# The edge stage of a graph layer woven into its dense stage

**Profile.** How to read it: one execution, slowest core, us unless ns; L and a number is a source line. 1 busy time by engine, 2 the same in 40 slices (tenths; PEclk the granted TensorE clock), 3 DMA queues, 4 the chain that set the end, 5 groups by cost and what they waited for, 6 DMA issues and landing times.

```text
span 1908.8 us, 37347 instructions
## 1 busy us (share of the span) xinstructions
PE 1776.9 (93%) x9120; PEld 1476.0 (77%) x9120; DVE 1537.5 (81%) x4113; ACT 1350.0 (71%) x2195; POOL 1119.8 (59%) x1309
## 2 busy tenths in 40 slices
PE   3899999999999999999999999998898888888886
PEld 2688888888888888888888888886777777777775
DVE  3888888888888888888888888887787777777776
ACT  2578878888888888888888888886655555555553
POOL 0455555555555555555555555532777777777773
PEclk9899999999999999999999999999999999999998
DMA  4377777777777777777777777776766566666562
GB/s 137 111 242 251 237 246 249 238 249 241 240 250 239 246 250 236 248 245 240 250 238 244 252 236 245 248 239 239 212 184 188 182 182 184 183 184 181 184 184 90
DMA packets 150840, 416.35 MB, mean 218 GB/s; under 512 B 48131, under 2 KB 48756, under 8 KB 150798
## 3 DMA queue, kind: packets, MB, share of 16 engines
q1 hardware_dynamic: 102126, 312.24, 48.1%
q0 software_dynamic: 48672, 103.63, 19.5%
HBM read 186.59 MB, written 233.41 MB: 220 GB/s over the span
## 4 chain that ended last, share of the span: by engine, by line
PE 75%; issue 11%; POOL 8%; DMA 2%; DVE 1%; ACT 1%; POOLq 1%; SPq 0%; ACTq 0%; DVEq 0%
PE pL L1031 10%; PE pL L1032 10%; PE pL L1035 10%; PE pR L1035 10%; PE pR L1032 10%; PE pR L1031 10%; PE pT L1075 5%; PE pS L1075 5%; POOL result L483 3%; PE pS L1114 3%; POOL sums L447 2%; POOL src_rows L447 2%; POOL x_rows L447 1%; DMA result<-out_rows,node_idx 1%; DMA z_src<-in_L_gnn_W_r 1%
## 5 line engine op out<-in xcount | busy, mean ns | idle before, releaser
L429 POOL DMA_INDIRECT dense_edges<-rec_stage x501 | 606.2, 1210 | 286.1 <-issue 188.9
L912 ACT ACTIVATE z_rows<-x_rows,xst_rs_nm 128x511 f32<-128x511 f32 x392 | 298.2, 808 | 157.9 <-DVE xst_rs_nm L613 157.9
L912 ACT ACTIVATE out_rows<-y_rows,yst_rs_nm 128x512 f32<-128x512 f32 x494 | 373.3, 805 | 5.0 <-DMA result<-out_rows 3.7
L1031 PE MATMUL pL<-ws_hi,z_T_hi 128*128 128x512 f32 x784 | 318.3, 406 | 0.0
L1031 PE MATMUL pR<-ws_hi,z_T_hi 128*128 128x512 f32 x784 | 317.4, 405 | 0.0
L1032 PE MATMUL pL<-ws_lo,z_T_hi 128*128 128x512 f32 x784 | 310.0, 395 | 0.0
L1032 PE MATMUL pR<-ws_lo,z_T_hi 128*128 128x512 f32 x784 | 309.5, 395 | 0.0
L637 DVE BATCH_NORM_STATS2 yst_bn<-y_rows 128x6 f32<-128x512 f32 x392 | 270.5, 690 | 6.7
L642 DVE BATCH_NORM_STATS2 xst_bn<-x_rows 128x6 f32<-128x512 f32 x392 | 264.0, 674 | 9.0 <-issue 8.9
L909 ACT ACTIVATE yst_sd<-yst_mv,eps 128x2 f32<-128x2 f32 x247 | 72.4, 293 | 222.5 <-DVE yst_mv L622 222.5
L1035 PE MATMUL pL<-ws_hi,z_T_lo 128*128 128x512 f32 x784 | 214.9, 395 | 0.0
(11 more groups left out here) (138 smaller groups left out, 3738.2 us busy)
## 6 DMA issues: line engine op xcount, KB each, us to landing
pass_b_sums<-sums SPq DMA_DIRECT2D x196, 514.0 KB, 5.4
x_rows<-in_x SPq DMA_DIRECT2D x196, 512.0 KB
result<-out_rows SPq DMA_DIRECT2D x196, 512.0 KB, 5.3
dense_edges<-rec_stage POOLq DMA_INDIRECT x501, 4.4
edge_idx<-dense_edges SPq DMA_DIRECT2D x102, 1.5 KB, 2.5
src_rows<-in_x,edge_idx POOLq DMA_INDIRECT x102, 3.5
x_rows<-in_x,edge_idx POOLq DMA_INDIRECT x102, 3.8
sums<-pass_b_sums,edge_idx POOLq DMA_INDIRECT x102, 3.7
```

Of the source, the lines that this page charges most:

```text
L429: pool.indirect_dma_start(out=dense[:, :], out_offset=bass.IndirectOffsetOnAxis(ap=STG[:, u, j, 3:4], axis=0), in_=STG[:, u, j, 0:3], in_o ...
L912: return a.activation(to, rows, ACT.Identity, bias=st[4][:, slot, t:t + 1], scale=st[3][:, slot, t:t + 1])
L1031: m_.matmul(bank, chunk(hi, k), w_hi[:, k, :], start=start and k == 0, stop=False)
```

**Starting point.**

| | before |
|---|---|
| median of 3 runs | 1912.04 us |
| profiled execution | 1911.18 us |
| span of its profile | 1908.8 us |
| mean granted TensorE clock | 0.979 of full speed |
| TensorE (PE) busy | 1776.9 us, 93% |
| VectorE (DVE) busy | 1537.5 us, 81% |
| ScalarE (ACT) busy | 1350.0 us, 71% |
| GpSimd (POOL) busy | 1119.8 us, 59% |
| memory traffic | 416.35 MB, mean 218 GB/s |

**Task.**

```python
# x: 50000 x 512 f32; 62500 edges sorted by dst: one self loop per node and 12500 more
h = layer_norm(x) * gamma + beta
summed = segment_sum(h[src], dst)
cnt = segment_sum(ones, dst)
out = (summed / maximum(cnt, 1)) @ W_l.T + b_l + h @ W_r.T
x = layernorm(x + relu(out) + x)
```

**Modification.** Both stages run in one loop of rounds. A round has two dense steps and the work of one window at a time, spread over the engines' orders with a lag: the window's list is loaded in round w + 4, its rows are gathered in w + 5, its differences summed and multiplied in w + 6, its rows totalled in w + 7, and written out in w + 8. There are 98 rounds with dense work and 111 with the last windows. A gather of `sums` waits only for the dense steps up to 2w + 8. The list is scattered in the order of the destinations, 32 blocks per 6 rounds, so that early windows are ready early; for this the record fields are transposed on TensorE in the setup. Each window is handled alone: eight small matmuls each time, no differences on VectorE, and its small per-row operations no longer cover two windows. Of PSUM, the transposed rows have two banks in place of four, and the windows have one bank for the summed differences (`PU`) and one for the product (`PA`). The sums have three slots in place of two in the dense steps.

```diff
-        PT2, PS2, PL2, PR2 = (two_banks(n) for n in ("pT", "pS", "pL", "pR"))
-        ZT2, PZ2 = (PT2, PS2), (PL2, PR2)
+        ZT, PL2, PR2, A2 = (two_banks(n) for n in ("pT", "pL", "pR", "pA"))
+        PZ2 = (PL2, PR2)
+        PU, PA = PS
...
+FIRST, LOOP_FROM, LOOP_TO = -3, 16, 94
+def run_rounds(eng, last, body):
+    loops = max(LOOP_TO - LOOP_FROM, 0) // BODY
+    for at in range(FIRST, LOOP_FROM):
+        body(at, None)
+    with eng.Fori(0, loops) as reg:
+        for u in range(BODY):
+            body(LOOP_FROM + u, reg)
+    for at in range(LOOP_FROM + BODY * loops, last):
+        body(at, None)
...
 # TensorE
                 if n.exists():
-                    if n.plus(-2).exists():
-                        pe.wait_ge(b_lo, n.plus(-2).times(1, 1))
+                    if s.exists():
+                        pe.wait_ge(b_lo, s.times(1, 1))
...
+            def summed_differences(w):
+                pe.wait_ge(a_sel, w.times(1, 1))
+                pe.wait_ge(a_zg, w.times(1, 1))
+                pe.wait_ge(a_zd, w.times(1, 1))
+                for k in range(KC):
+                    m_.matmul(chunk(PU, k), chunk(ZG[:, w.slot(2), :], k), SEL[:, :], start=True, stop=False)
+                    last = m_.matmul(chunk(PU, k), chunk(ZD[:, w.slot(2), :], k), SEL[:, :], start=False, stop=True)
+                last.then_inc(a_U, 1)
...
+            def one_round(q, reg):
+                w5, w6 = window_of(q, reg, 5), window_of(q, reg, 6)
+                first, second = steps_of(q, reg)
+                step_b(first)
+                if w6.exists():
+                    summed_differences(w6)
+                step_b(second)
+                if w6.exists():
+                    window_product(w6)
+                if w5.exists():
+                    dst_columns(w5)
             def fast():
-                run_steps(pe, NG, 5, 3, step_b)
-                pe.wait_ge(b_lo, NG)
-                pe.wait_ge(b_y, NG)
-                run_steps(pe, NA, 5, 2, step_a)
+                run_rounds(pe, LAST, one_round)
...
 # VectorE: the window's parts at four places of each dense step
+                step_b(first, sources_scaled, None, selected, counts_inverted)
+                step_b(second, next_source_stats, low_parts_of_window, totals, window_ends)
...
 # ScalarE: after the copy, after the high part, after the roots, after the output rows
+                step_b(first, nothing, sources, root_of_window, out_of_window)
+                step_b(second, high_part, nothing, wide_dst, root_of_sources)
...
 # GpSimd
+            def one_round(q, reg):
+                first, second = steps_of(q, reg)
+                if first.exists():
+                    copied_stats(first)
+                if window_of(q, reg, 5).exists():
+                    gather_window(window_of(q, reg, 5))
+                if second.exists():
+                    copied_stats(second)
+                scatter(q, reg)
+                if window_of(q, reg, 8).exists():
+                    scatter_out(window_of(q, reg, 8))
```

More of the change, by code:

```diff
@@ L34 @@
 UNROLL = 6
+BODY = 6
 WINDOW = 128
@@ L66, in turn @@
             return m * (self.at // n) + k
[L67 to L81, removed]
+        return self.reg * (m * (self.per // n)) + (m * (self.at // n) + k)
+def run_rounds(eng, last, body):
[7 more added lines that the diff above has]
+        body(at, None)
 def gnn_kernel(nc, x, src, dst, w_l, b_l, w_r, gamma, beta, out):
@@ L95, in gnn_kernel @@
     MORE = max(E - N, 0)
[L96 to L101, removed]
+    NW = max(-(-MORE // STRIDE), 1)
+    ROWS = NW * STRIDE + WINDOW
+    QB = C // P
+    ROUNDS = NG // 2
+    LAST = max(ROUNDS + 2, NW + 9)
+    PER_BODY = -(-C * BODY // LOOP_TO)
+    QUOTA = [PER_BODY * (u + 1) // BODY - PER_BODY * u // BODY for u in range(BODY)]
+    CPAD = PER_BODY * -(-C // PER_BODY)
+    PER_BLOCK = P * N // E
     SUMW = D + 4
@@ L104, in gnn_kernel, with blocks_for, ready_step @@
     SROWS = LANES * -(-(N + LANES) // LANES)
-    DIFFS = KC // 2 * LANES
     STATW = D + 2
-    assert C <= D
+    assert C <= D and C % P == 0 and NG % 2 == 0 and P * N % E == 0
+    def blocks_for(w):
+        return min(-(-(STRIDE * w + WINDOW + MARGIN) // (P - PER_BLOCK)), C)
+    def ready_step(w):
+        return min(2 * w + 8, NG - 1)
+    for w in range(NW):
+        assert blocks_for(w) <= PER_BODY * (w + 4) // BODY or blocks_for(w) == C and w + 4 >= LOOP_TO
+        assert PER_BLOCK * blocks_for(w) + MARGIN < GROUP * (ready_step(w) + 1) or ready_step(w) == NG - 1
+        assert PER_BLOCK * blocks_for(w) + MARGIN < N - GROUP or ready_step(w) == NG - 1
     dense = nc.dram_tensor("dense_edges", (ROWS, 3), i32, kind="Internal").ap()
@@ L145, in stats, with window_stats @@
                     sb(name + "_sd", [LANES, 2, PAIR]), both[:, :, :, 0], both[:, :, :, 1], both, slots)
[L147 to L152, removed]
+        xs, ys = stats("xst", UNROLL), stats("yst")
+        def window_stats(name):
+            both = sb(name + "_rs_nm", [LANES, 2, 2])
+            return (sb(name + "_bn", [LANES, 2, 6]), sb(name + "_mv", [LANES, 2, 2]), sb(name + "_sd", [LANES, 2]),
+                    both[:, :, 0], both[:, :, 1])
+        gs, ya = window_stats("gst"), window_stats("yat")
+        NB = sb("src_minus_rs", [LANES, 2])
+        IDX = sb("edge_idx", [LANES, 3, 3], i32)
+        NID = sb("node_idx", [LANES, BODY], i32)
+        DCF = sb("dst_f", [LANES, 2])
+        CNT, RC = sb("count", [LANES, 2]), sb("rcount", [LANES, 2])
+        slot_far = sb("slot_far", [LANES, 1])
         lane_no = sb("lane_no", [LANES, 1])
         earlier = sb("earlier", [LANES, LANES])
[L156 to L161, removed]
+        lists = [b[0:P, i, 0:C] for b in (YA, OA, ZG) for i in range(2)]
+        lists += [T[0:P, 2, i, 0:C] for i in range(PAIR)]
+        e_d, e_s, e_next, e_run, e_prev, e_no = (b.bitcast(i32) for b in lists[0:6])
+        f_a, f_b = lists[6:8]
+        f_v, f_nl = (TA[0:P, i, 0:C] for i in range(2))
+        late = sb("late", [P, QB], i32)
         v_sum = sb("v_sum", [P, 1])
@@ L193, in gnn_kernel @@
         b_st = [sem(f"b_out_stored{i}") for i in range(2)]
-        b_ts = [sem(f"b_sums_stored{i}") for i in range(2)]
+        b_ts = [sem(f"b_sums_stored{i}") for i in range(3)]
         b_bn, b_var, b_sd, b_rs, b_nm = (sem("b_x_" + n) for n in ("bn", "var", "sd", "rs", "nm"))
         b_zn, b_T, b_hi, b_lo, b_z = (sem("b_" + n) for n in ("z_rows", "z_T_psum", "hi", "lo", "product"))
-        b_stat = sem("b_stats_negated")
+        b_stat = sem("b_stats_copied")
         b_t, b_y, b_ybn, b_yvar, b_ysd, b_yrs, b_ynm, b_out = (
@@ L236, in node_rows, with window_rows, steps_of, window_of @@
             return rows.rearrange("(p t) d -> p t d", t=PAIR)
[L238 to L254, removed]
+        def window_rows(w):
+            if w.reg is None:
+                return dense[w.at * STRIDE:w.at * STRIDE + WINDOW, :]
+            return dense[bass.ds(w.times(STRIDE, 0), WINDOW), :]
+        def steps_of(q, reg):
+            return [Step(2 * q + h, NG, 2 * BODY, reg) for h in range(2)]
+        def window_of(q, reg, lag):
+            return Step(q - lag, NW, BODY, reg)
+        def rows_stored(eng, stores, w):
+            need = Step(ready_step(w.at) if w.reg is None else 2 * w.at + 8, NG, 2 * BODY, w.reg)
+            for d in range(len(stores)):
+                one = need.plus(-d)
+                wait_alone(eng, stores[one.slot(len(stores))], one.turn(len(stores), 16, 16))
+        def blocks_before(q):
+            return PER_BODY * (q // BODY) + sum(QUOTA[:q % BODY])
         def wait_alone(eng, semaphore, value):
@@ L333, in b_store @@
                 sp.dma_start(node_rows(out, s), O[:, s.slot(2), :, :]).then_inc(b_st[s.slot(2)], 16)
[L335 to L352, removed]
-                    sp.wait_ge(s_tail, 16)
[L354 to L362, removed]
+            def a_load(w, q, reg):
+                if w.reg is None and w.at == 0:
+                    sp.wait_ge(s_tail, 16)
+                    for u in range(3):
+                        sp.wait_ge(b_sc[u], 16 * QUOTA[u])
+                done = Step(q - 1, LOOP_TO, BODY, reg)
+                if done.exists():
+                    u = done.slot(BODY)
+                    wait_alone(sp, b_sc[u], done.turn(BODY, 16 * QUOTA[u], 16 * QUOTA[u]))
+                if w.plus(-3).exists():
+                    wait_alone(sp, a_gg[w.plus(-3).slot(2)], w.plus(-3).turn(2, 16, 16))
+                    wait_alone(sp, a_gx[w.slot(3)], w.turn(3, 16))
+                    wait_alone(sp, a_gt[w.slot(3)], w.turn(3, 16))
+                    wait_alone(sp, a_wide, w.plus(-3).times(1, 1))
+                    wait_alone(sp, a_prep, w.plus(-3).times(1, 1))
+                sp.dma_start(IDX[:, w.slot(3), :], window_rows(w)).then_inc(a_idx[w.slot(3)], 16)
@@ L364, in fast @@
+            def one_round(q, reg):
+                for h, s in enumerate(steps_of(q, reg)):
```

(200 more changed lines are left out.)

517 lines of the change are left out of this document (198 added, 319 removed).

**Outcome.** The edit cost 6.3% of the run time.

The changed kernel takes 2032.8 us (median of 4 runs, 2029.74 to 2035.61), against 1912.22 us for the kernel before in the same comparison (4 runs, 1911.33 to 1915.09). The ratio is 1.0627, with a 95% interval from 1.0608 to 1.0646: slower by 6.3%.

What follows compares the result with a forecast made beforehand. TensorE was taken as the bound, with the change filling idle time: setup 63 us, six windowless rounds 78, 92 full rounds 1628, tail 83, making 1852; 10 us for waits gave 1862 us, range 1838 to 1902.

Steps and rivals of the forecast that it cites:

- TensorE's work in a round: In the full woven rounds: two dense steps at 6.47 us and one window at 4.75 us, 17.7 us a round.
- VectorE close behind but not over: In a full round VectorE has dense work 11.0 us, window work 4.3 and small operations about 1: 16.3 of 17.7 us.
- The allowance for waits: In the woven rounds: VectorE's delays reach TensorE sooner with one pair of transposed-row banks; 0.1 us a round, 10 in all.
- The head and the tail: Before and after full rounds: setup about 63 us, six windowless rounds 78; about ten window-only rounds at 7.5, plus drain, 83.
- The way to the other side: In full rounds: VectorE's and ScalarE's fixed orders delay TensorE over 0.7 us, rounds 18.4 us or more; slower, chance 0.10.

**Why the prediction was wrong.**

The prediction was 1862 us, in a range from 1838 to 1902 us, with a chance of 0.87 for faster. Measured were 2032.8 us.

**The main cause.** Two waits that the change itself brought in hold up the rounds, and neither is a lack of engine time. One, in most rounds: the load of each window's small edge list stands so late in SyncE's order that list, gather of the source rows, VectorE's statistics of them, the dense rows behind these, and SyncE's next loads form a circle, which took 18.35 us where it was followed; VectorE waited for source rows 76 times. With that load moved up by one dense step alone the kernel took 1923.0 us, 109.8 us less. Two, in every sixth round: VectorE's loop now turns every 488 instructions, and each of the 12 jumps back leaves it without instructions for 4.2 to 5.2 us. With the loop written out besides, the kernel took 1869.1 us. The two edits together give back 163.7 us, and with them the change is faster than the kernel before by 2.3%. In the profiled spans 106 us of this are less idle time of TensorE, and 60 us are less busy time for the same matmuls (1839.3 to 1779.1 us), at a granted clock of 0.989 in place of 0.964.

**TensorE's work in a round: right.** The prediction put two dense steps at 6.47 us each and one window at 4.75 us, 17.7 us in all, if TensorE never waits. The undisturbed rounds of the changed kernel took 17.6 us, and with both waits gone 92 rounds took 17.64 us on average.

**VectorE close behind but not over: right.** 16.3 of 17.7 us, 92%, was forecast from its dense work, its window work and about 1 us of small operations that no longer cover two windows. With both waits gone it is busy for 275.4 of 300 us, 92%.

**The allowance for waits, 0.1 us a round: this step failed.** A round was put at 17.8 us, 17.7 of TensorE's work and 0.1 of waits. The prediction sized the waits between engines by how full each engine is. It read VectorE's slack from the dense stage and never followed the transfers whose landing VectorE's fixed order now waits for, nor the length of its code. Measured were 19.45 us a round in place of 17.8, over 92 rounds 151 us more. It is the circle through SyncE's late list load and the standstills at VectorE's jumps: with both gone the round took 17.64. TensorE's lower clock is a part of it: between 400 and 1000 us it was busy for 563 us in 31 rounds, 18.2 us each at 0.97 and 0.98, and idle for the other 1.2 us of a round. The clock came back to 1.00 when the waits went, so that part is a consequence of them too.

**The head and the tail.** Setup and the six rounds without a window were put at 141 us; the first window's transpose, at the end of the sixth, started at 139.4. The windows alone and the drain were put at 83 us, at 7.5 us a round. They took 105 us (2033.7 - 1928.5), and 104 us with both edits, in rounds of 7.7 to 10.6 us. This term was 22 us too small; its 7.5 us a round came from no row, and the nine rounds after the last full one took 9.3 us each. In these last rounds TensorE waits for VectorE's totals and its matrix of equal destinations, because a window's steps through the single banks follow one another. That was read from the waits of the kernel with both edits (21.0 and 12.8 us in its last 100 us) and not tested. The sum closes: 151 + 22 - 2 = 171 us, against 2033.7 - 1862 = 172 us. That the kernel with both edits came within 7 us of 1862 is in part luck: its full rounds were 15 us shorter than forecast (92 times 17.64 in place of 17.8), and its end 21 us longer.

**The way to the other side.** The prediction named one: VectorE's and ScalarE's orders hold TensorE up by over 0.7 us a round. Its price per round was right: it gave 1935 us for rounds of 18.6 us, so 2013 for the measured 19.45, and the longer end makes the other 20. VectorE's order is indeed where it hit. But the reason behind it, too much work in the order, was not the one at work, and 0.10 was too little for it.

**Why one repair looked weak.** Writing out VectorE's loop alone gave 21.4 us, although 58 us of standstill went. Its wait for the gathered rows rose from 176.1 to 238.5 us, and TensorE's idle time fell by only 3.9 us. On top of the early list the same edit gave 53.9 us. Here two waits in series on one engine covered for each other, and the worth of the one was only seen with the other gone.

**Why a long turn costs.** In the kernel before, with nothing changed but the turns of VectorE's dense loop, 18 steps (452 instructions) in place of 6 (162) made it 1969.9 us, and 12 steps (307) made it 2007.3, against 1911.1 us. The single run with 12 steps lost more than the other as it has 14 such jumps and not 9. The trace shows the sequencer with nothing to run between the jump and the next instruction, and it shows instructions being fetched then: between 180 and 1230 us the kernel before has no packet on an instruction queue, with 18 steps there are 52 and with 12 steps 62, and each standstill has one inside. The packets do not carry their engine's name, but only VectorE's code differs between these kernels. The Trainium skill, "Runtime: NRT & Kernel Launch", section "Instruction fetch mechanics", says that most engines hold two pages of 256 instructions each, that TensorE holds 2048 instructions, that fetching ahead is only sequential, and that a jump to a page no longer held waits for a transfer. The traces agree in kind: VectorE's turns of 307, 452 and 488 instructions stand still, its turns of 162 and 278 do not, and TensorE's turn of 630 does not either. Turns of under 512 instructions stalled here, which fits whole pages being held or dropped. But where the pages begin was not measured, so why 278 passes and 307 does not stays open.

**What to carry to other kernels.**

When two stages are woven together, add up the engines' work first, but then walk once around every circle that leads through a transfer: where the list is issued, what stands ahead of it in the queue's order, when it lands, which in-order engine meets it, and what behind that meeting lets the next issue go. If the circle is longer than a round, issue the transfer earlier; here one small load, moved by half a round, was worth 110 us. And look at the number of instructions in a loop's turn on each engine: a longer turn that carries no more work per step can cost several us at every jump back.

**What the runs showed of the hardware.**

- A jump back on VectorE took 0.3 us with turns of 162 and 278 instructions and 4.1 to 5.4 us with turns of 307 and 452, in otherwise the same kernel. Among the long turns the shorter was the worse, as it jumps more often: 12 steps cost 96 us in all (a single run), 18 steps 59 us.
- With the long turns packets move on the instruction queue in every turn, one of them inside each standstill; with turns of 162 instructions none moved between 180 and 1230 us, and with turns of 278 none between 1480 and 1815 us. With VectorE's loop written out packets moved too (95 in all, 129 with the loop), but VectorE never waited on issue for more than 0.5 us.
- A load of 1.5 KB through SyncE's queue took 7.1 us to land in the median of the changed kernel, and 2.5 us in the edge stage of the kernel before. In the changed kernel the 512 KB loads and stores of the dense steps go through the same queue; whether they are the reason was not tested.
